# A graph network on one core: one gather step in eight of the last layer, and the last step of every fifth group in the attention's first pass, fetched by TensorE

### Which function is being tuned?

```python
# attention layer (q, v fetched by the edge's source node)
q = (x @ Wq).reshape(n, H, D); k = (x @ Wk).reshape(n, H, D); v = (x @ Wv).reshape(n, H, D)
scores = jnp.einsum('ehd,ehd->eh', q[row], k[col]) / math.sqrt(D)
...
out = jax.ops.segment_sum(v[row] * alpha[..., None], col, num_segments=n)
...
# last layer
msg = jax.nn.relu(x[src] + edge_attr)
aggr = jax.ops.segment_sum(msg, dst, num_segments=x.shape[0])
```

### What does the change do?

For the last step of every second group in the last layer (55 steps), and for the last step of every fifth group in the first pass apart from the first two such groups (20 steps), GpSimd issues no gather. The source nodes of these steps' edges are written to HBM in the sorting rounds and loaded back as one row, broadcast to all partitions. VectorE compares the row with the node numbers, which makes 25 selectors of 128x128 at once; TensorE multiplies them with the 25 blocks of the table that SBUF still holds, into one PSUM bank; ScalarE copies the sum to the place where the gather would have put the rows. In the last layer VectorE's one-hot matrices are now made by one operation of 512 columns a group instead of four of 128. The semaphores "rounds", "pairs_made" and "sums_copied" got other names.

```diff
+PAIRS_E = NG // 2
+BPAIRS = UNROLL // 2
+PICK = 2 * U - 1
+EVERY = RING * U
+PICKS = 2 * (BODIES - 1)
+FIRST_PICK = UNROLL * U + EVERY - 1
...
         # SyncE, sorting rounds
+                if r == AFTER_TABLES + 10:
+                    sp.wait_ge(sem("params_ready"), 6)
+                    sp.dma_start(edge_src[:, :], edge_src_rows[:, :]).then_inc(sem("table_stored"), 16)
+                    sp.dma_start(pick_src[:, :], pick_src_rows[:, :]).then_inc(sem("table_stored"), 16)
+                    sp.wait_ge(sem("table_stored"), 32)
...
         # GpSimd, both gathers
-                    for u in range(U):
+                    for u in range(U - picked_in(j, first) if phase == 0 else by_pool(j)):
...
         # VectorE, first pass
+            def select_nodes(n, place, landed):
+                v.wait_ge(sem(f"pick_src_in{place}"), landed * 16)
+                v.tensor_tensor(pick_home[place].rearrange("p (b e) -> p b e", b=NW), pick_row[:, place, :].unsqueeze(1).to_broadcast([P, NW, P]),
+                                node_of[:, :].unsqueeze(2).to_broadcast([P, NW, P]), ALU.is_equal).then_inc(sem("selectors_made"), 1)
...
+                if picked_in(j, first):
+                    v.wait_ge(sem("selection_copied"), ROUNDS + 2 * k - 1 + j // RING)
...
+                if j == RING - 2 and not first:
+                    v.wait_ge(sem("selected"), ROUNDS + 2 * k - 2)
+                    select_nodes(2 * k - 1, 1, k)
+                if j == UNROLL - 2 and not last:
+                    if not first:
+                        v.wait_ge(sem("selected"), ROUNDS + 2 * k - 1)
+                    select_nodes(2 * k, 0, k + 1)
...
         # VectorE, last layer
-                make_onehot(onehot[:, j % RING, :], g, sem("e_onehot"))
-                v.wait_ge(sem(f"gathered{j % RING}"), all_gathered(1, k, j))
+                v.tensor_tensor(onehot[:, j % RING, :].rearrange("p (u c) -> p u c", u=U), iota_node[:, :].unsqueeze(1).to_broadcast([P, U, P]),
+                                dloc[:, bass.DynSlice(g * U, U)].unsqueeze(2).to_broadcast([P, U, P]), ALU.is_equal).then_inc(sem("e_onehot"), 1)
+                if j % 2:
+                    v.wait_ge(sem("selection_copied"), ROUNDS + PICKS + pair_of(k, j) + 1)
+                v.wait_ge(sem(f"gathered{j % RING}"), edges_gathered(k, j))
...
+                ahead = j // 2 + 2
+                if j % 2 and not (last and ahead >= BPAIRS):
+                    v.wait_ge(sem("selected"), ROUNDS + PICKS + pair_of(k, j) + 1)
+                    select_rows(k + 1 + ahead // BPAIRS, ahead % BPAIRS)
...
         # ScalarE, first pass and last layer
+                    a.activation(gath[:, EVERY - 1, :], ps[:, pick_bank[place]:pick_bank[place] + 2 * D], ACT.Copy).then_inc(sem("selection_copied"), 1)
...
+                    a.activation(gath_lo[(j + 1) % RING][:, U - 1, :], ps[:, B7:B7 + D], ACT.Copy).then_inc(sem("selection_copied"), 1)
...
         # TensorE, first pass
+            PICK_BLOCKS = {RING - 1: range(0, 6), 0: range(6, 12), 1: range(12, 18), 2: range(18, NW)}
...
+                for b in blocks:
+                    i = pe.matmul(ps[:, at:at + 2 * D], pick_home[place][:, b * P:(b + 1) * P], qkv3[:, b, 0:2 * D], start=b == 0, stop=b == NW - 1)
...
         # TensorE, last layer
+            HALF_BLOCKS = [range(0, NW // 2), range(NW // 2, NW)]
...
+                for b in blocks:
+                    i = pe.matmul(ps[:, B7:B7 + D], sel_home[home][:, b * P:(b + 1) * P], h[:, b, :], start=b == 0, stop=b == NW - 1)
...
+            def sum_edges(k, j, first, last):
+                g = k * UNROLL + j
+                ahead = j // 2 + 1
+                if not (last and ahead >= BPAIRS):
+                    pick(pair_of(k, j) + 1, ahead % BPAIRS, HALF_BLOCKS[j % 2])
+                pe.wait_ge(sem("e_onehot"), g + 1)
+                pe.wait_ge(sem("e_relu"), g + 1)
...
```

More of the change, by code:

```diff
@@ L131, in gnn_kernel @@
         sums_rows = nc.dram_tensor("sums_rows", [ROUNDS * P, UW], U16, kind="Internal").ap()
+        edge_src = nc.dram_tensor("edge_src", [PAIRS_E, P], F32, kind="Internal").ap()
+        pick_src = nc.dram_tensor("pick_src", [PICKS, P], F32, kind="Internal").ap()
         h3_rows = nc.dram_tensor("h3_rows", [NPAD, D], F32, kind="Internal").ap()
@@ L230, in gnn_kernel @@
         sums_row = sb("sums_row", [1, NU], I32)
+        pick_src_rows = sb("pick_src_rows", [PICKS, P])
+        pick_row = sb("pick_row", [P, 2, P])
+        node_of = sb("node_of", [P, NW])
+        edge_src_rows = sb("edge_src_rows", [PAIRS_E, P])
         fine_idx = score[:, 0:FS].bitcast(F16).rearrange("p (s k) -> p s k", k=2)
@@ L241, in gnn_kernel @@
         assert FROM + NSH * PS // 2 <= LINE
+        picked_src = [score[:, i * P:(i + 1) * P] for i in range(BPAIRS)]
+        sel_home = [bufA, bufB, bufA, bufB, bufC]
+        pick_home = [scratch[:, i * NPAD:(i + 1) * NPAD] for i in range(2)]
+        pick_bank = [4 * BANK, 5 * BANK]
         gath_u16 = gath[:, :, :].rearrange("p a b -> p (a b)").bitcast(U16)
@@ L345, in over_groups, with over_bodies, pair_of, by_pool @@
                     halfway()
+        def over_bodies(eng, body):
+            for j in range(UNROLL):
+                body(0, j, True, False)
+            with eng.Fori(1, BODIES - 1) as k:
+                for j in range(UNROLL):
+                    body(k, j, False, False)
+            for j in range(UNROLL):
+                body(BODIES - 1, j, False, True)
+        def pair_of(k, j):
+            return k * BPAIRS + j // 2
+        def by_pool(j):
+            return U - j % 2
+        def edges_gathered(k, j):
+            per_body = by_pool(0) + by_pool(1)
+            here = by_pool(j) if j < RING else per_body
+            fetched = (NG // RING) * 16 * U - (16 * PICKS if j % RING == RING - 1 else 0)
+            return fetched + (k * per_body + here) * 16
+        def picked_in(j, first):
+            return not first and j % RING == RING - 1
+        def attended(k, j):
+            if j % RING < RING - 1:
+                return all_gathered(0, k, j)
+            if isinstance(k, int) and k == 0:
+                return slot_uses(k, j) * 16 * U
+            return slot_uses(k, j) * 16 * (U - 1) + 2 * 16
         def odd_groups(k, j):
@@ L375, in gnn_kernel @@
         FIRST_LOADS = INDEX_LOADS + 16 * 2
-        CONSTS = 19
+        CONSTS = 20
         def sort_tiles(eng, half, body):
@@ L485, in _, with park @@
             store_rows(qv_rows, qkv3, sem("qv_out"), 0, 2 * D)
-            def park(k, j, first):
-                sp.wait_ge(sem(f"gathered{j % RING}"), all_gathered(0, k, j))
+            def park(k, j, first, last):
+                if not last and j % RING == RING - 2:
+                    n, place = (2 * k, 0) if j < RING else (2 * k + 1, 1)
+                    if not first:
+                        hold(sp, sem("selectors_made"), ROUNDS + n - 1, "sp")
+                    sp.dma_start(pick_row[:, place, :], pick_src[bass.DynSlice(n, 1), :].rearrange("a e -> (a e)").partition_broadcast(P)).then_inc(sem(f"pick_src_in{place}"), 16)
+                if picked_in(j, first):
+                    sp.wait_ge(sem("selection_copied"), ROUNDS + 2 * k - 1 + j // RING)
+                sp.wait_ge(sem(f"gathered{j % RING}"), attended(k, j))
                 sp.dma_start(v_park[bass.DynSlice((k * UNROLL + j) * P, P), :].rearrange("p (u f) -> p u f", u=U),
                              ring[j % RING]).then_inc(sem(f"parked{j % RING}"), 16)
-            over_groups(sp, park)
+            over_bodies(sp, park)
             for j in range(RING):
@@ L507, in _, with load_sources @@
             sp.wait_ge(sem("c_summed"), NG)
+            def load_sources(pair, place):
+                sp.dma_start(picked_src[place], edge_src[bass.DynSlice(pair, 1), :].rearrange("a e -> (a e)").partition_broadcast(P)).then_inc(sem(f"ring_in_lo{place}"), 16)
             for w in range(NW):
                 load_sums(NW + w, sem("a2_made"), w - 1 if w >= RAWS else 0)
+                if w == RAWS - 1:
+                    for i in range(BPAIRS):
+                        load_sources(i, i)
             store_rows(h3_rows, h, sem("normed"), 5 * NW, D)
@@ L518, in _, with load_edges @@
             sp.wait_ge(sem("a2_made"), NW)
-            def load_edges(k, j, first, attr=None):
+            def load_edges(k, j, first, last, attr=None):
                 if first and j < RING:
@@ L529, in load_edges @@
                     sp.dma_start(ring[j % RING][:, u, :], attr[bass.DynSlice(r, P), :]).then_inc(sem(f"ring_in{j % RING}"), 16)
+                if j % 2 and not last:
+                    hold(sp, sem("selectors_made"), ROUNDS + PICKS + pair_of(k, j) + 1, "sp")
+                    load_sources(pair_of(k, j) + BPAIRS, j // 2)
             with sp.If_ne(flag, 0):
-                over_groups(sp, lambda k, j, first: load_edges(k, j, first, edges_sorted))
```

(118 more changed lines are left out.)

4 lines of the change are left out of this document (2 added, 2 removed).

### Where does the old version spend its time?

One profiled execution on the slowest core, in us unless ns is written; L12 is line 12 of the kernel. 1 busy time (PEld: TensorE's weight loads), 2 busy tenths in 40 slices (PEclk: granted clock), 3 DMA queues, 4 the chain that ended last, 5 costly groups with the idle time before them and its releaser, 6 DMA issues.

```text
span 2169.2 us, 32334 instructions
## 1 busy us (share of the span) xinstructions
PE 1361.1 (63%) x8095; PEld 1147.3 (53%) x8096; DVE 1189.8 (55%) x2886; ACT 515.1 (24%) x1010; POOL 942.8 (43%) x964
## 2 busy tenths in 40 slices
PE   4554899986566666666528877589944444344445
PEld 2333788876454454545427764589933333333333
DVE  5755788856554444444588896687742233332234
ACT  1233333334111111111104875300011111111112
POOL 1000000003777777777806510100057777777773
PEclk9555899997655555555558998899955555555556
DMA  3112555523555555555514861024434333333332
GB/s 87 65 50 83 172 165 171 167 66 119 147 157 158 159 156 155 156 158 157 153 32 124 254 178 46 1 76 143 128 105 106 104 105 106 105 101 106 106 105 65
DMA packets 283027, 260.23 MB, mean 120 GB/s; under 512 B 34018, under 2 KB 260662, under 8 KB 282678
## 3 DMA queue, kind: packets, MB, share of 16 engines
q1 hardware_dynamic: 245846, 168.61, 25.6%
q0 software_dynamic: 37088, 90.44, 16.5%
HBM read 188.77 MB, written 70.15 MB: 119 GB/s over the span
## 4 chain that ended last, share of the span: by engine, by line
POOL 19%; PE 15%; issue 8%; DVE 7%; ACT 1%; POOLq 0%; DMA 0%; DVEq 0%; ACTq 0%
POOL gath L591 19%; PE ps L1965 5%; PE ps L1726 5%; DVE scratch L1192 1%; PE ps L1739 1%; PE ps L1944 1%; PE ps L1937 1%; DVE stat L698 1%; DVE qkv L417 0%; DVE key L1183 0%; PE ps L1928 0%; PE ps L1612 0%; DVE score L1192 0%; PE ps L1656 0%; DVE mv L701 0%
## 5 line engine op out<-in xcount | busy, mean ns | idle before, releaser
L591 POOL DMA_INDIRECT gath<-qv_rows,idx_stage x440 | 425.2, 966 | 641.0 <-DMA qv_rows<-qkv 507.3
L591 POOL DMA_INDIRECT gath<-h_rows,idx_stage x440 | 419.2, 953 | 357.9 <-DMA h_rows<-h 224.1
L1726 PE MATMUL ps<-onehot,gath 128*128 128x128 f32 x880 | 227.8, 441 | 329.3 <-DVE onehot L720 220.5
L1726 PEld LDWEIGHTS ps<-onehot,gath 128*128 128x128 f32 x880 | 195.9, 328 | 361.8 <-issue 361.8
L1394 DVE TENSOR_TENSOR gath<-gath 128x512 f32<-128x512 f32 x110 | 77.3, 702 | 389.1 <-DMA gath<-h_rows,idx_stage 389.1
L1875 PE MATMUL ps<-qkv,hT 128*128 x880 | 221.6, 432 | 83.8 <-ACT hT L1510 83.5
L720 DVE TENSOR_SCALAR onehot<-iota_node,dloc 128x128 f32<-128x128 f32 x1124 | 251.9, 295 | 19.3 <-PE ps L1726 17.0
L1875 PEld LDWEIGHTS ps<-qkv,hT 128*128 128x128 f32 x880 | 191.1, 320 | 124.7 <-issue 124.4
L1161 DVE TENSOR_TENSOR hT<-ps,gath 128x512 f32<-128x512 f32 x110 | 76.1, 692 | 270.6 <-issue 203.3
L1612 PE MATMUL ps<-ident,onehot 128*128 128x128 f32 x444 | 120.7, 426 | 125.8 <-DVE onehot L720 125.8
L1487 ACT ACTIVATE qkv<-ps 128x800 uint16 x152 | 127.2, 837 | 266.7 <-PE ps L1805 266.7
(11 more groups left out here) (295 smaller groups left out, 1702.0 us busy)
## 6 DMA issues: line engine op xcount, KB each, us to landing
gath<-sums_rows SPq DMA_DIRECT2D x200, 200.0 KB, 2.9
sums_rows<-qkv SPq DMA_DIRECT2D x152, 200.0 KB, 1.9
v_park<-gath SPq DMA_DIRECT2D x110, 256.0 KB, 3.2
gath<-v_park SPq DMA_DIRECT2D x110, 256.0 KB, 3.9
gath<-in_edge_attr SPq DMA_DIRECT2D x440, 64.0 KB
gath<-qv_rows,idx_stage POOLq DMA_INDIRECT x440
gath<-h_rows,idx_stage POOLq DMA_INDIRECT x440
qv_rows<-qkv SPq DMA_DIRECT2D x5, 640.0 KB, 3.5
```

Of the source, the lines that this page charges most:

```text
L591: pool.indirect_dma_start(gath[:, i, 0:width], None, table[:, :], bass.IndirectOffsetOnAxis(ap=idx_stage[:, j // RING, i:i + 1], axis=0)). ...
L1726: i = pe.matmul(acc[:, bass.DynSlice(at[u], P)], m if by_feature else o, o if by_feature else m, start=False, stop=False, skip_group_check ...
```

### What were the times without the change?

| | |
|---|---|
| median of three runs | 2175.35 us |
| the profiled execution's own time | 2171.2 us |
| its span | 2169.2 us |
| PE / DVE / POOL busy | 63% / 55% / 43% |
| gathers from qv_rows (440) | 425.2 us busy, 966 ns each |
| gathers from h_rows (440) | 419.2 us busy, 953 ns each |
| chain that ended last | POOL 19%, PE 15%, issue 8%, DVE 7% |
| TensorE's mean granted clock | 0.67 |

### What was predicted before the run?

GpSimd's gathers, about 1.25 us a step, were taken to set the pace in both stages. From 2175 us, 94 us of gathers removed and 7 us of additions gave 2088 us, range 2076 to 2118.

### Did it help?

New time over old: 1.0564, so slower.

The changed kernel takes 2296.91 us, the median of four runs (2294.82 to 2300.97), against 2174.96 us for the kernel before on the same chip: a ratio of 1.0564, 95% interval 1.0546 to 1.0582. It is 122 us slower, where 87 us faster was forecast.

What follows compares the result with a forecast made beforehand.

Steps and rivals of the forecast that it cites:

- The gathers taken out: Last layer and first pass: 55 and 20 gathers fewer at 1.25 us each, 94 us saved, all on the path.
- TensorE's load and clock: Both stages: 25 products a pick (5.6 us last layer, 11 us first pass) fit, as the clock rises from 0.50.
- The strongest way to the other side: Both stages: PE's clock stays near 0.50, so PE paces; adds 275 and 240 us, about 2600 us; slower 0.05.
- the case of a mean clock near 0.7: Both stages: PE's clock averages near 0.7, which would bring the time back to 2190 us.
- VectorE's comparison: Each pick: the new 3,200-column comparison takes about 3.5 us; with the rest about 6.3 us a pair, it fits.
- The small additions: Two extra stores in the sorting rounds, first selectors and first pick before the last layer: perhaps 7 us together.

### Why was the prediction wrong?

The forecast was 2088 us, in a range of 2076 to 2118, and a chance of 0.93 for faster; measured were 2296.91 us.

**The main cause.** A pick is one step of 128 rows that TensorE fetches in place of a gather. The selectors for it are made by VectorE in one comparison of 3,200 columns with both inputs in SBUF, 3.48 us long, 75 times. A gather of GpSimd that starts while it runs does not proceed until it has ended, and ends 0.83 us after it: 3.73 us instead of 0.94. GpSimd's gathers are what sets the pace of both stages, so each hold is on the path. With the comparisons reduced to one column, and every matrix product, copy and wait of the picks kept, the kernel took 2109.7 us beside 2187.19 for the kernel before, a ratio of 0.965; with them in full the ratio is 1.0564. With 76 such comparisons added to the kernel before, and no pick, it took 2379.72 us beside 2187.19; with one of their inputs read from PSUM instead, at the same 3.48 us each, 2194.91 us.

The Trainium skill describes such a hold in "SBUF — State Buffer", under "SBUF: two separate sides": VectorE and GpSimd share one pair of ports, which is held for a whole instruction, among others by a VectorE operation with two SBUF inputs against a GpSimd operation that reads SBUF. The runs here agree: 192.5 us with both inputs in SBUF, 8 us with one in PSUM. A gather reads its indices (idx_stage) from SBUF; that it is this reading that is held was not tested.

**The gathers taken out: right.** 75 steps of 1.25 us, 94 us, were said to lie on the path. With the long comparisons out, all but five, the kernel was 77 us faster than before. Of the 17 us that are missing, the trace puts 12 on the five comparisons that this kernel still held. Operations of 512 columns with two SBUF inputs held gathers too: the addition of the edges' attributes for 8.5 us (1.4 in the trace of the kernel before), and the new form of the one-hot matrices for 8.4 us. The forecast did not price that form at all, and it was not put back alone. Together this is more than 17 us; the only trace of the kernel before is from another chip, on which it took 2175 us and not 2187, so the sum can't be closed.

**TensorE's load and clock: right.** It was said that 25 products a pick would fit since TensorE's clock would rise from 0.50. It was granted 0.88 in the first pass and 0.91 in the last layer. With the long comparisons out it was granted 0.96 in the last layer, 86% busy at that, and was busy for 7.9 us in a pair of groups, where 7.6 had been forecast. The gathers did not wait for it. The strongest way to the other side was named as a clock that stays low, about 2600 us; the time did end on the other side, but by another way. The sum of that way was also off. It took the excess over the stages as they were before (10 us a pair, 25 us per five groups) and added it to the 2088 us in which the gathers are already taken out. Added to the 2175 us of before and the 7 us, it gives about 2700 us, and the case of a mean clock near 0.7 gives about 2280 instead of 2190.

**VectorE's comparison: the step that failed.** It was sized at 3.5 us, which is what it took, and set against VectorE's own spare time ("with the rest about 6.3 us a pair, it fits"; 6.0 were measured). That tested it for the wrong resource: its effect on the gathers was put at nothing. The sum took GpSimd's 1.25 us a step as fixed, whatever VectorE does. What the runs showed in its place is that each hold costs the gather about 2.8 us. From the stages' lengths (first gather's start to the last one's, 558.0 and 552.1 us before), the first pass lost 27.6 us although 25 us of gathers were taken out, 52.6 / 20 = 2.6 us a pick, and the last layer lost 95.1 us although 69 were taken out, 164 / 55 = 3.0 us a pick, one-hot matrices included. A pick saves 1.25 us of gathering and costs more than twice that.

**The small additions: about right.** 7 us were allowed for the stores, the first selectors and the first pick. The span grew by 127.7 us from one trace to the other (2169.2 to 2296.9), of which 27.6 and 95.1 lie in the two stages. That leaves 5 us, by one trace of each kernel.

**What the trace of before could have told.** Its longest gathers took 4,588 ns and 2,337 ns against a median of 946 and 944. Such outliers on the engine that sets the pace ask what ran beside them; that question was not put. The trace of the kernel before has the answer: both start under a long VectorE operation with two inputs in SBUF.

```profile
567.33 3.88 DVE L979 TENSOR_TENSOR keep<-scratch 128x3583 bf16<-128x3583 f32 x1
567.44 4.59 POOL L591 DMA_INDIRECT gath<-qv_rows,idx_stage  x1 [0.30 <-issue]
...
1584.35 3.48 DVE L1385 TENSOR_TENSOR x<-x,rows 128x3200 f32<-128x3200 f32 x1
...
1586.36 2.34 POOL L591 DMA_INDIRECT gath<-h_rows,idx_stage  x1 [224.13 <-DMA h_rows<-h]
```

The first of these gathers ends 0.82 us after the operation under which it started, the second 0.87 us.

### What carries over to other kernels?

Where gathers issued by GpSimd set the pace, price work moved to VectorE by whether it has two inputs in SBUF and by the length of one instruction, not only by VectorE's free time. (A long operation with a scalar can hold a gather too, see below.) If it can't read one input from PSUM, cut it into short instructions: the same comparison in five pieces took the changed kernel from 1.0564 to 0.9925 of the time before, each against the kernel before on its own chip. And a mean that rises while the median stands still (1380 ns against 947) means that few instructions are held for long: look on the timeline for what they start under.

### What did the runs show of the hardware that had not been expected?

- A gather is held only if it starts under the VectorE instruction. One that began 0.56 us before a comparison of 3.48 us ended 0.91 us into it. Two that began 0.02 us after a comparison did were not held either (0.95 us), and those comparisons took 3.54 us instead of 3.48.
- A held gather ends 0.81 to 0.83 us after VectorE's instruction: so do 110 of the 112 gathers over 1.1 us in the changed kernel's trace. A free one takes 0.94 us in all.
- The gather does not hold VectorE's comparison in turn: 61 of the 75 began while a gather was running, and they took 3.48 us.
- One input in PSUM is enough to be free of it, with 512 columns as with 3,200: in the changed kernel 70 gathers start under the first pass's multiplication of 512 columns, which reads PSUM and SBUF, and none takes more than 0.95 us.
- A row broadcast along the columns counts as an SBUF input like any other: all the comparisons read only 128 + 25 different columns.
- Between pieces that follow one another a gather mostly gets in: with the comparison in five pieces, 192 of the 216 gathers that started under a piece took at most 1.3 us, and the longest 1.56. Under three operations of 512 columns in a row one did not and took 2.09 us. What decides between the two was not settled.
- Operations with a scalar for each partition, 25 of 128 columns in a row, held gathers hardly at all (0.94 to 1.07 us). That may be because each is so short. Most of the gathers that took longer than usual end 0.81 to 0.82 us after the operation under which they started. And one gather that started under a long operation with a scalar, with one input in SBUF, was held to its end and 0.82 us more, in the kernel with the comparisons read from PSUM:

```profile
589.17 1.08 DVE L1144 TENSOR_SCALAR hT<-keep 128x3586 bf16<-128x3586 bf16 x1
...
589.42 1.65 POOL L591 DMA_INDIRECT gath<-qv_rows,idx_stage  x1 [0.30 <-issue]
```

- With the picks in and the long comparisons out, TensorE was granted 0.96 of full speed over 450 us of the last layer, 86% busy. In the kernel before, 41% busy, it had been granted 0.50 there.
